# Adjacency products that add to two PSUM banks in turn

### What is the reference?

```python
agg = adj @ layernorm(x)                        # adj is 8192 x 8192
x = x + relu(concat([layernorm(x), agg]) @ weight + bias)
h = gelu(layernorm(x) @ W1 + b1)                # 128 -> 512
probs = softmax(h @ Wg + bg)                    # 8 experts
e = argmax(probs)
x = x + probs[e] * (h @ Wd[e] + bd[e])
```

### Which lines change?

From block 1 on, product n of a block adds to bank `AGG + s` when n is even and to `SUM2 + s` when it is odd, with a start and a stop flag for each of the two sums. Block 0 stays as it was. At chunk 2 ScalarE now copies the second sum to `pre`, and at chunk 3 VectorE adds the first sum, the bias and `pre` into `turned`. For the last block the copy and the addition come right behind its last products.

```diff
+        SUM2 = 6
...
             def aggregate_copy(q, s):
 
                 act.wait_ge(part_done, q * NH + NH)
-                act.activation(turned[:], ps[:, AGG + s, :], ACT.Identity, bias=gbc[:]).then_inc(agt_done, 1)
+                if isinstance(q, int) and q == 0:
+                    act.activation(turned[:], ps[:, AGG + s, :], ACT.Identity, bias=gbc[:]).then_inc(agt_done, 1)
+                else:
+                    act.wait_ge(x2_done, q)
+                    act.copy(pre[:], ps[:, SUM2 + s, :]).then_inc(second_done, 1)
...
+            def add_sums(q, s):
+
+                dve.wait_ge(second_done, q)
+                nc.vector.scalar_tensor_tensor(out=turned[:], in0=ps[:, AGG + s, :], scalar=gbc[:], in1=pre[:],
+                                               op0=ALU.add, op1=ALU.add).then_inc(agt_done, 1)
+
             def behind(q, s, c, xcount):
+                if c == 3 and not (isinstance(q, int) and q == 0):
+                    add_sums(q, s)
                 if c == 5:
...
                 split_lo(NB - 1, c)
+            add_sums(NB - 1, 1)
             normalise2(2, 2, 32)
...
             def chunk(b, s, c, halves=range(HC)):
+                sums = [ps[:, AGG + s, :]] * 2 if isinstance(b, int) and b == 0 else [ps[:, AGG + s, :], ps[:, SUM2 + s, :]]
+                apart = 1 if isinstance(b, int) and b == 0 else 2
                 for j in [c * HC + h for h in halves]:
                     pe.wait_ge(lo_done, b * NH + (j + 1))
                     for g in range(GH):
                         k = j * GH + g
                         zs, ns = slice(k * P, (k + 1) * P), slice(g * BN, (g + 1) * BN)
-                        last = split_product(ps[:, AGG + s, :], zh[:, zs], zl[:, zs], hi[:, j % HL, ns],
-                                             lo[:, j % HL, ns], start=(k == 0), stop=(k == G * NC - 1))
+                        factors = ((zh[:, zs], hi[:, j % HL, ns]), (zh[:, zs], lo[:, j % HL, ns]), (zl[:, zs], hi[:, j % HL, ns]))
+                        for f, (weights, moving) in enumerate(factors):
+                            n = 3 * k + f
+                            last = nc.tensor.matmul(sums[n % 2], weights, moving, start=(n < apart),
+                                                    stop=(n >= 3 * G * NC - apart))
                     last.then_inc(part_done, 1)
```

More of the change, by code:

```diff
@@ L204, in bass_gnn_moe_kernel @@
         zu_done, zh_done, zl_done = sem("zu_done"), sem("zh_done"), sem("zl_done")
-        u_done = sem("u_done")
+        u_done, second_done = sem("u_done"), sem("second_done")
         agt_done, ag_turned, pre_done, x2_done = sem("agt_done"), sem("ag_turned"), sem("pre_done"), sem("x2_done")
```

### What does the profiler show before the change?

One profiled execution on the slowest core, in us unless ns is written; L12 is line 12 of the kernel. 1 busy time (PEld: TensorE's weight loads), 2 busy tenths in 40 slices (PEclk: granted clock), 3 DMA queues, 4 the chain that ended last, 5 costly groups with the idle time before them and its releaser, 6 DMA issues. The chain is left out here.

```text
span 966.2 us, 16331 instructions
## 1 busy us (share of the span) xinstructions
PE 949.1 (98%) x4934; PEld 787.8 (82%) x4935; DVE 807.9 (84%) x1421; ACT 716.0 (74%) x951; POOL 424.5 (44%) x450
## 2 busy tenths in 40 slices
PE   8999999999999999999999999999999999999995
PEld 6888778787878788787878787878787877999995
DVE  6998889898989898989898989898989898667663
ACT  5887878787877777777777777777777777555552
POOL 5991305251515151515151515151524235577764
PEclk9999999999999999999999999999999999999998
DMA  9998998999898989898989998999999986123320
GB/s 345 416 361 328 361 366 331 356 348 365 334 365 336 364 337 366 331 365 334 363 338 359 338 367 341 360 340 373 368 414 370 359 329 253 32 73 103 88 76 24
DMA packets 61816, 299.02 MB, mean 309 GB/s; under 512 B 9145, under 2 KB 19772, under 8 KB 29136
## 3 DMA queue, kind: packets, MB, share of 16 engines
q1 hardware_dynamic: 57312, 289.73, 79.4%
q0 software_dynamic: 4320, 8.53, 2.5%
q10 hardware_dynamic: 144, 0.26, 0.1%
HBM read 289.36 MB, written 9.59 MB: 309 GB/s over the span
## 5 line engine op out<-in xcount | busy, mean ns | idle before, releaser
L538 DVE TENSOR_TENSOR lo<-raw,hi 128x1024 fp32r<-128x1024 f32 x512 | 612.1, 1223 | 71.1 <-ACT hi L386 53.7
L386 ACT CAST hi<-raw 128x1024 fp32r<-128x1024 f32 x512 | 534.5, 1053 | 162.1 <-PE ps L1018 145.3
L1016 PE MATMUL ps<-hi,zh 128*128 128x512 f32 x1024 | 408.0, 398 | 3.0 <-DVE zl L566 1.5
L1018 PE MATMUL ps<-hi,zl 128*128 128x512 f32 x1024 | 399.5, 390 | 0.0
L1017 PE MATMUL ps<-lo,zh 128*128 128x512 f32 x1024 | 399.0, 390 | 0.0
L1016 PEld LDWEIGHTS ps<-hi,zh 128*128 128x128 f32 x1024 | 192.3, 188 | 56.8 <-DVE lo L538 14.7
L1018 PEld LDWEIGHTS ps<-hi,zl 128*128 128x128 f32 x1024 | 192.3, 188 | 41.5
L1017 PEld LDWEIGHTS ps<-lo,zh 128*128 128x128 f32 x1024 | 192.5, 188 | 37.9
L933 POOL TENSOR_TENSOR ms<-st 128x4 f32<-128x4 f32 x32 | 38.5, 1202 | 310.9 <-DVE st L545 310.9
L958 POOL DMA_INDIRECT buckets<-rows,slot x64 | 69.2, 1081 | 164.9 <-DVE slot L689 149.6
L949 POOL TENSOR_TENSOR ex<-cst,df 128x32 f32<-128x32 f32 x16 | 99.7, 6231 | 11.1 <-DVE df L656 11.1
(11 more groups left out here) (111 smaller groups left out, 717.6 us busy)
## 6 DMA issues: line engine op xcount, KB each, us to landing
raw<-in_adj SPq DMA_DIRECT2D x255, 1024.0 KB, 5.6
xg<-in_x SPq DMA_DIRECT2D x32, 256.0 KB, 5.6
u<-buckets SPq DMA_DIRECT2D x72, 66.0 KB, 2.0
hid<-in_xt SPq DMA_DIRECT2D x15, 256.0 KB, 7.1
u<-in_wd SPq DMA_DIRECT2D x4, 512.0 KB, 7.5
out<-o,ids POOLq DMA_INDIRECT x71, 2.3
raw<-in_adj SPq DMA_DIRECT2D x2, 512.0 KB, 7.6
buckets<-rows,slot POOLq DMA_INDIRECT x64
```

The costliest lines, as they stand in the source:

```text
L386: act.copy(hi[:, j % HL, :], raw[:, c % RAW, h, :]).then_inc(hi_done, 1)
L538: nc.vector.tensor_tensor(lo[:, j % HL, :], raw[:, c % RAW, h, :], hi[:, j % HL, :].bitcast(F32), ALU.subtract).then_inc(lo_done, 1)
L1016: nc.tensor.matmul(dst, ah, bh, start=start, stop=False)
L1018: return nc.tensor.matmul(dst, al, bh, start=False, stop=stop)
```

### How long did it take before?

| | before |
|---|---|
| median of three runs | 967.98 us |
| the profiled execution | 969.88 us |
| its span | 966.2 us |
| TensorE matmul busy | 949.1 us, 98% |
| VectorE busy | 807.9 us, 84% |
| ScalarE busy | 716.0 us, 74% |
| GpSimd busy | 424.5 us, 44% |
| DMA | 299.02 MB, mean 309 GB/s |
| granted TensorE clock, 200 to 800 us | 1.00 of full speed |

### What happened to the run time?

New time over old: 1.0028, so close to no change.

The changed kernel takes 971.37 us (median of 11 runs, 969.64 to 973.44), the kernel before, run beside it, 968.81 us (11 runs, 967.69 to 969.75). The ratio is 1.0028, with a 95% interval of 1.0020 to 1.0036: slower by 2.6 us, with 1.9 to 3.5 us inside the interval. The profiled execution of the changed kernel took 969.64 us with a span of 967.8 us. It is the fastest of the eleven, and it gained time ahead of the part that matters here: the first product of the routing's count starts at 162.43 us instead of 163.44, 1.0 us earlier than in the profile before. So the two spans differ by 1.6 us only, and distances inside the traces say more than the spans.

The account below looks back on a forecast made before the run. TensorE was taken to set the pace, with no gain or cost from changing banks and the additions in the blocks absorbed; only the last block's +0.8 us, perhaps partly hidden, counted: 967.98 + 0.7 = 968.7 us, range 965.5 to 972.5.

Parts of the forecast that it names:

- A change of bank neither gains nor costs: TensorE's products alternating between two PSUM banks: within 0.01 us a change of bank gives and costs nothing, so no new pace.
- 5 ns lost: A change of bank costs 5 ns on each of 2,880 products: about 983 us; slower by over 0.2% had 0.19.
- 2 ns gained: A bubble of 2 ns saved on each of 2,880 products: 963 us; faster by over 0.2% had 0.15.
- VectorE's lead absorbs the additions: In the blocks, VectorE's idle time, some 6 us in 48, absorbs 0.69 us per addition; fifteen additions cost nothing.
- The addition behind the last block is exposed: Behind the last block, copy, addition and normalisation end near 827.6, delaying the turning that started at 826.80: +0.8 us.
- hidden later: Some of the last block's +0.8 us might be hidden later, so 0.7 us was added to the time.

### Why was the prediction right in its range and short in its sum?

The forecast was 968.7 us, 0.7 us over the kernel before and most likely within 0.2% of it. Measured were 971.37 us, 2.6 us over the kernel before (ratio 1.0028, 1.0020 to 1.0036). That is inside the range of 965.5 to 972.5, but slower by more than 0.2%, to which only a chance of 0.19 had been given. It is inside by the width of the range and not by the sum, which had 0.7 of the 2.6 us.

**The main cause.** The change adds up the products in two banks, and the two sums have to be added. This puts an addition of 0.75 us on VectorE ahead of work that TensorE waits for, at two places. Behind the last block it stands ahead of the normalisation of a tile pair: 0.70 us of waiting, and 1.18 us more because TensorE's sequencer (the part that issues its instructions and loads its registers) now stands at that wait instead of loading the experts' offsets while matmuls drain. In the last block it stands on a VectorE that has no idle time there: 0.69 us. Together 2.57 us, where 2.56 were measured. With the last addition moved behind the normalisation alone the kernel took 969.62 us against 968.32, and both gaps behind the last block were gone. With this and the sums of block 14 in one bank it took 969.07 us (ratio 1.0008, 0.9999 to 1.0017), and the last block took 51.26 us as before the change, instead of 51.95.

**A change of bank neither gains nor costs: right.** The prediction read this from three products of the hidden layer, at a resolution of 0.01 us, and took as its strongest rivals 5 ns lost or 2 ns gained on each product. The changed kernel changes banks 191 times in a block, and its block takes 49.33 us, as before. Over seven blocks the difference is 0.11 us in 345, all in a single block: less than 0.1 ns for each product. With the experts' offsets loaded ahead of TensorE's wait for VectorE, and likewise with block 14 in one bank, twelve blocks took 591.92 us, exactly as before the change. Both rivals are excluded.

**VectorE's lead absorbs the additions: right in the loop, wrong in the last block.** The step took the idle time of VectorE from 300 to 400 us (12.6 us in 100, some 6 us in a block) and applied it to all blocks. It counted fifteen additions in them; there are fourteen, thirteen ahead of the last block and one in it, and the fifteenth is the exposed one behind it. For the thirteen it holds: 0.75 us of work, and most of the blocks as long as before. Six of the sixty blocks in the five profiles with additions were 0.1 to 0.6 us longer, each where GpSimd's part of the layer norm came late; whether the additions have a share in that stays open. But the last block has the table of the experts on VectorE besides, and TensorE already waited there, for 0.17 us at 788.78. A stretch that is short of VectorE passes an addition on nearly in full: the wait became 0.84 us, and the block 0.69 us longer. With block 14 added up in one bank, which takes this addition away, it was 0.19 us again. The trace gave a warning: before the change TensorE's matmuls waited three times for the low parts between 700 and 826 us, all in the last block, and not at all from 300 to 500 us. The waits of the kernel before, 700 to 826 us:

```profile
PE ps L1016 <- DVE lo L538: 1.0, 3, 0.5
```

**The addition behind the last block is exposed: the mechanism right, the size too small.** The prediction let the copy, the addition and the normalisation follow one another ahead of the turning of a tile pair and had +0.8 us for it; it was 0.70. It left out what the wait does to the queue of TensorE, a term of 1.18 us. Behind the turning stands a load of twelve expert offsets. Before, nothing held TensorE's sequencer at the turning, so it could reach the load with up to 1.4 us of hidden products still to drain (twelve, 0.12 us apart), and the load did not show: 0.22 us from the turning to the expert's first product. Now the sequencer stands at the wait for VectorE, and the load starts only when the turning is issued: 1.30 us. With the load moved ahead of that wait the distance was 0.28 us, the wait itself stayed at 0.53 us, and the kernel took 970.03 us, 1.0018 of the kernel before instead of 1.0028. The intervals of the two ratios overlap; the distances in the trace settle it. The Trainium skill, TensorE: Matmul & The Clock Gate, section Architectural detail: the array is 16× 32×32, not 1× 128×128, gives TensorE a queue of 64 instructions; the trace before agrees in so far as work issued ahead covered the load, and no run here shows the depth.

**Nothing of this was hidden later.** The prediction thought that some of it might be. From the second turning on, each later turning of the changed kernel is 1.63 to 1.69 us behind that of the kernel before (830.23 and 831.90 us, 949.97 and 951.64 us). That is the 2.57 us and the 0.11 us of a loop block, less the 1.01 us that this profile was ahead. TensorE sets the pace of the second stage (busy 50.00 of 50 us from 900 to 950 us, 3.43 us a pair), and a start that is late stays late.

**Time behind a releaser's name.** The trace puts the gap ahead of the expert's products down to ScalarE's activation of the hidden layer (0.86 us). Its last activation for that pair had started at 823.73 and taken 0.49 us, so it was done some four microseconds before the products started at 828.59. An engine named as releaser that had long been done means another cause; the run with the load moved showed which.

### What carries over to other kernels?

Price an added instruction at the tightest block, not at the mean of the loop: the last block, written out behind the loop, had the same structure and 0.17 us of waiting where the others had none, and there 0.69 us of the addition's 0.74 showed. When a new wait is put on an engine that loads registers or takes other slow steps of its sequencer soon after, count those steps as well: a start that was 0.70 us late cost 1.88 us. And the order on a helper engine is worth a look before its load: the same addition two instructions later on VectorE cost nothing behind the last block.

### What did the runs show of the hardware that was not expected?

Products with a change of the stationary operand each time start 0.227 us apart at the full granted clock (1.00, 2.4 GHz), whether they add to the same bank or to two in turn. Timeline of TensorE in the changed kernel:

```profile
395.64 0.39 PE L1045 MATMUL ps<-hi,zh 128*128 128x512 f32 x1
395.87 0.39 PE L1045 MATMUL ps<-lo,zh 128*128 128x512 f32 x1
...
400.86 0.39 PE L1045 MATMUL ps<-hi,zl 128*128 128x512 f32 x1
```

These are 24 starts in a row: 5.22 us for 23 steps, 0.227 us each. Twelve products of half the size, 256 columns, started 0.12 us apart before the change. The difference, 0.107 us for 256 columns, is one column in a cycle of 2.4 GHz. At that rate 512 columns take 0.213 us, and some 0.013 us remain for each product of either size; the bank has no part in it. The Trainium skill, TensorE: Matmul & The Clock Gate, section Back-to-back issue gap, has N / 2.4 + 2.5 ns for a single gap, which is 216 ns at 512 columns, and about 131 ns for a sustained stream of weight loads and products. This stream ran at 227 ns a product, so neither holds here, and the measurement decides.

And the loading of twelve offsets from SBUF into registers of TensorE's sequencer, with the waits beside it, takes about 1.1 us when nothing covers it (1.30 against 0.22 us).
